# A bank for each of the first three batches at the front of a transformer block, and its feed-forward input in three bf16 parts

## The chip, the cores and the metric

The kernel runs on one core of one Trainium2 chip. The metric is the device time of one execution in microseconds (us). Most executions of a kernel agree within a third of a percent or so of each other; the three runs shown here lie 0.9% apart.

## The reference

Eight sequences of 256 tokens with 128 channels go through a conditioned projection, causal attention with 16 heads and rotary positions, and a conditioned feed-forward block with binarized weights. Cut to what matters:

```python
# x: (8, 256, 128), cond: (8, 64)
styles = cond @ (affine_w / 8).T + affine_b                      # (8, 128)
ws     = weight[None] * styles[:, None, :]
dcoefs = rsqrt(sum(ws * ws, axis=2) + 1e-08)
y      = einsum('blc,oc->blo', x * styles[:, None, :], weight)
y      = clip(y * dcoefs[:, None, :] + bias, -256, 256)

q, k, v = split_heads(y @ Wq.T + bq), split_heads(y @ Wk.T + bk), split_heads(y @ Wv.T + bv)
q, k    = rope(q), rope(k)                                       # 16 heads of 8
att     = softmax(where(tril, einsum('bhqd,bhkd->bhqk', q, k) / sqrt(8), -inf))
x       = x + merge_heads(att @ v) @ Wo.T + bo

U      = (cond @ W_dec + b_dec).reshape(8, 129, 30)
param  = einsum('bik,kj->bij', U, V)                             # (8, 129, 128)
o2     = einsum('bsd,bde->bse', x, param[:, :-1]) + param[:, -1][:, None]
bw1    = mean(abs(w1), axis=1, keepdims=True) * sign(w1)         # (512, 128), w2 alike
h      = gelu(o2 @ bw1.T + b1)
return x + h @ bw2.T + b2
```

## The kernel before

Channels lie on the 128 partitions and tokens along the free dimension, so X is 128 x 2048. Everything is written out by hand: each engine has its own list of steps, every step waits on semaphores, and each engine works its list strictly in order. The order of these lists is what sets the order of the work.

**The front of a batch** turns its 256 tokens into q, k and v: `modulate` (ACT, XM), `y_product` (PE, one f32 product), `demodulate` (ACT), `clip` (DVE, Y), `qk_product` (PE), `take_qk` (ACT, with the biases), the rotary terms `cosine`, `rope_sine` or `sine` and `rope_sum` (DVE for batches 0 and 1, with POOL doing the cosine of batch 1; POOL from batch 2 on), `part1` (ACT) and `split` (POOL; `split_first` on DVE for batch 0), which cut q and k into three bf16 parts. `v_product` and `take_v` make the values. All of PE's products of a front write one PSUM bank, PIN; so `y_product(b)` waits for `take_v(b - 1)`.

**Stacking.** SP stores the parts to a scratch in memory (`store_parts`, lines 257 and 261) and loads them back head by head onto partitions (`stack_rows`, lines 280 to 283, four loads for each half of the heads), so that one product over stacked rows gives scores of f32 accuracy. There are three stack slots, QS and KS. DVE fills the constant rows of slots 0 and 1 (`set_rows`); `copy_rows`, two DMAs on ACT's queue, copies those of slot 0 to slot 2.

**Scores.** A batch's scores are made twice. `scores_for_max` (lines 377 and 379, twelve units, in the banks PSM0 to PSM2) gives DVE the row maxima (`reduce_max`, line 972). `split_max` (DVE), `turn_max` (PE, through PIN) and `take_max` (ACT) make rows of them, which `place_max` (two DMAs, line 290) puts into the stack. Then `scores` (lines 409 to 415, banks PST0 to PST2) gives the transposed scores less their maxima, which ACT exponentiates (line 704).

**Stages.** Stage s runs `scores(s)` and `scores_for_max(s + 1)` in twelve ticks. In between lie the front of batch s + 3, and the end of batch s - 1: `pv` (values, line 432), `take_out`, `turn_out`, `normalise`, `turn_heads`, `take_heads`, `out_product` and `residual`. At the end of stage 4, SP turns the decoded weights around in memory (`turn_decoded`). The front of batches 0 to 2 and `scores_for_max(0)` lie ahead of stage 0.

**Loads.** SP issues CONDAFF, WVEC, X of batch 0, WQKV, ROWSB, ROPE and X of batch 1. ACT issues WDEC, the rest of X, MATS, VDEC, W12 and W12N (`load_bulk`, lines 645 to 650) from its first microsecond on.

**The feed-forward block** takes two batches (a pair p, 512 columns) at a time: `o2_product` (line 543, two f32 products into PIN), `take_o2` (DVE, line 1070, adds the bias and makes the f32 O2), four `h_product` (line 555, f32, signs of w1 as weights), `hidden` (ACT, Gelu, line 813), four `f_product` accumulated in one bank (line 573; the last pair in two halves, line 565), and `finish` (DVE). `o2_product(p)` waits until `take_o2(p - 1)` has read PIN. An f32 product stands in the trace as two MATMUL records; a product of three bf16 parts would be three. `signs` and `mean_magnitudes` (ACT) make the weights and their scale.

## Time and profile before

| | |
|---|---|
| median of three runs | 188.08 us (186.80 to 188.41) |
| profiled execution | 186.44 us, of which the span is 184.6 us |
| busy share of the span | PE 80%, weight loads 57%, DVE 56%, ACT 56%, POOL 32% |
| mean granted clock of TensorE | 0.952 |
| first product, first score product, first scores of stage 0 | 6.98, 36.90, 48.65 us |

The span runs from the first to the last instruction of the profiled execution; its own time has 1.8 us around that. PE's records are pipelined: a record of 0.22 us may start 0.06 us after the one before. The pace of PE is therefore read from starts, or from the chain of waits, where each record counts only from the end of the one before. Engine names: PE is TensorE's products, PEld its weight loads, DVE VectorE, ACT ScalarE, POOL GpSimd, and SPq and ACTq the queues that issue DMAs.

### The profile page before, as it was taken

The numbers are of one execution on the slowest core, as the hardware profiler recorded it, in microseconds if no ns is written. First come the engines' busy times: TensorE is split into PE (matmuls) and PEld (weight loads), VectorE is DVE, ScalarE is ACT, GpSimd is POOL, SyncE is SP. The second block draws the span as 40 slices with busy tenths as digits, with TensorE's granted clock in tenths as the row PEclk, the third lists the DMA queues.
The fourth block names the chain that finished last, engine by engine and source line by source line (L and its number), as shares of the span: only waits on it lengthen the run. The fifth ranks groups of instructions, "written<-read, shape, count | busy, mean of one in ns | idle before, by whom it ended". The sixth has DMA issues, their size and how long they took to land.

```text
span 184.6 us, 4123 instructions
## 1 busy us (share of the span) xinstructions
PE 147.9 (80%) x1574; PEld 105.6 (57%) x1574; DVE 102.5 (56%) x200; ACT 102.5 (56%) x213; POOL 59.1 (32%) x60
## 2 busy tenths in 40 slices
PE   0224890099578999999999999579999999999992
PEld 0202340076466686886886987476889765454461
DVE  0105794086869488587685985764982502050253
ACT  3103354005799599596895976552875767444230
POOL 7000043206849638568388296050000000000000
PEclk9999998557999999999999999978999999999999
DMA  5980078557127354446382283452000000001013
GB/s 190 384 320 0 0 206 212 164 154 113 51 75 174 90 133 75 118 104 108 91 166 68 80 157 90 83 135 47 5 2 5 2 4 0 0 0 57 0 57 114
DMA packets 14801, 17.69 MB, mean 96 GB/s; under 512 B 2166, under 2 KB 12006, under 8 KB 14612
## 3 DMA queue, kind: packets, MB, share of 16 engines
q1 hardware_dynamic: 13830, 13.05, 28.8%
q10 hardware_dynamic: 952, 4.39, 7.4%
q8 instruction: 12, 0.20, 0.5%
q14 instruction: 7, 0.06, 0.1%
HBM read 10.64 MB, written 5.37 MB: 87 GB/s over the span
## 4 chain that ended last, share of the span: by engine, by line
PE 34%; POOL 28%; issue 18%; DMA 8%; ACT 4%; DVE 4%; SPq 3%; POOLq 0%; ACTq 0%
POOL RS L870 8%; PE PST L555 6%; PE PSM L573 6%; DMA X<-xT 5%; POOL REST L884 4%; POOL PARTS L890 4%; POOL RP L878 4%; POOL RC L863 4%; PE POUT L432 3%; ACT PARTS L689 3%; POOL PARTS L887 2%; PE PIN L543 2%; PE PSM L565 2%; PE PSM L555 2%; PE PST L409 2%
## 5 line engine op out<-in xcount | busy, mean ns | idle before, releaser
L972 DVE TENSOR_REDUCE MX<-PSM 128x2 f32<-128x512 f32 (+1 forms) x96 | 61.5, 683 | 30.0 <-PE PSM L379 29.4
L704 ACT ACTIVATE PX<-PST 128x512 f32<-128x512 f32 x96 | 52.2, 591 | 11.5 <-PE PST L410 8.8
L379 PE MATMUL PSM<-KS,QS 128*128 128x128 bf16 x256 | 35.4, 230 | 9.3 <-DMA KS<-parts 9.1
L379 PEld LDWEIGHTS PSM<-KS,QS 128*128 128x128 bf16 x256 | 22.2, 103 | 12.4 <-DMA KS<-parts 9.5
L863 POOL TENSOR_TENSOR RC<-QK,ROPE 128x512 f32<-128x512 f32 x7 | 9.9, 1417 | 47.6 <-ACT QK L682 47.6
L409 PE MATMUL PST<-QS,KS 128*128 128x128 bf16 x128 | 21.3, 221 | 3.7 <-DMA QS<-NM 2.9
L377 PE MATMUL PSM<-KS,QS 65*128 65x128 bf16 x128 | 22.6, 230 | 0.2 <-DVE MX L972 0.2
L432 PE MATMUL POUT<-PX,VA 128*32 128x256 f32 x256 | 20.4, 391 | 1.9 <-ACT PX L704 1.9
L410 PE MATMUL PST<-QS,KS 65*128 65x128 bf16 x128 | 21.3, 221 | 0.0
L682 ACT ACTIVATE QK<-PIN,WVEC 128x256 f32<-128x256 f32 x16 | 6.7, 470 | 16.6 <-PE PIN L353 16.3
L409 PEld LDWEIGHTS PST<-QS,KS 128*128 128x128 bf16 x128 | 12.3, 99 | 5.8 <-DMA QS<-NM 3.7
L870 POOL TENSOR_TENSOR RS<-QK,ROPE 64x512 f32<-64x512 f32 x12 | 15.3, 1279 | 0.9
L377 PEld LDWEIGHTS PSM<-KS,QS 65*128 65x128 bf16 x128 | 12.9, 103 | 2.5 <-DVE MX L972 1.6
L410 PEld LDWEIGHTS PST<-QS,KS 65*128 65x128 bf16 x128 | 12.6, 98 | 1.2
L415 PE MATMUL PST<-QS,KS 128*128 128x128 bf16 x128 | 12.7, 224 | 0.5 <-ACT PX L704 0.5
L435 PE MATMUL POUT<-PX,VA 128*32 128x128 f32 x256 | 12.8, 273 | 0.0
L730 ACT ACTIVATE NM<-PIN 16x256 bf16<-16x256 bf16 x16 | 5.8, 363 | 12.1 <-PE PIN L392 12.1
L435 PEld LDWEIGHTS POUT<-PX,VA 128*32 128x32 f32 x256 | 8.4, 111 | 5.8 <-issue 0.4
L555 PE MATMUL PST<-PX,SG1F 128*128 128x512 f32 x24 | 11.6, 597 | 0.0
L352 PE MATMUL PIN<-Y,WQKV 128*128 128x256 f32 x16 | 6.8, 512 | 5.8 <-DVE Y L941 5.8
L813 ACT ACTIVATE PX<-PST,WVEC,ALPHA 128x512 f32<-128x512 f32 x12 | 9.0, 777 | 4.0 <-PE PST L555 3.8
L573 PE MATMUL PSM<-PX,SG2F 128*128 128x512 f32 x24 | 11.1, 592 | 0.0
(95 smaller groups left out, 233.3 us busy)
## 6 DMA issues: line engine op xcount, KB each, us to landing
parts<-PARTS SPq DMA_DIRECT2D x32, 128.0 KB, 1.9
KS<-parts SPq DMA_DIRECT2D x16, 128.0 KB, 3.9
QS<-parts SPq DMA_DIRECT2D x16, 128.0 KB, 3.9
QS<-parts SPq DMA_DIRECT2D x16, 64.0 KB, 3.6
KS<-parts SPq DMA_DIRECT2D x16, 64.0 KB, 4.1
PX<-wdec ACTq DMA_DIRECT2D x1, 967.5 KB, 4.9
X<-xT ACTq DMA_DIRECT2D x1, 768.0 KB, 7.0
outT<-PX SPq DMA_DIRECT2D x3, 256.0 KB, 2.5
```

What stands on the lines that cost most here:

```text
L377: mm(out[:, at:at + P], QS[s][0:KST, h, q], KS[s][0:KST, h, 0:P], start=True, stop=True)
L379: m = mm(out[:, at:at + P], QS[s][:, h, q], KS[s][:, h, q], start=True, stop=True)
L409: mm(out[:, i * L:i * L + P], KS[s][:, h, 0:P], QS[s][:, h, 0:P], start=True, stop=True)
L410: m = mm(out[:, i * L + P:(i + 1) * L], KS[s][0:KST, h, 0:P], QS[s][0:KST, h, P:L], start=True, stop=True)
L432: mm(POUT[32 * j:32 * j + 32, cols:cols + L], values(b, 0, half, g, j), PX[:, px + g, j * L:(j + 1) * L], start=(g == 0), stop=False, skip ...
L435: m = mm(POUT[32 * j:32 * j + 32, cols + P:cols + L], values(b, 1, half, g, j), PX[:, px + 2, (4 * g + j) * P:(4 * g + j + 1) * P], start= ...
L555: mm(PH[n][:, :], SG1F[:, n * P:(n + 1) * P], O2[:, p % 2, :], start=True, stop=True) \
L573: m = mm(PF[p % 2][:, :], SG2F[:, n * P:(n + 1) * P], HS[p % 2][:, n, :], start=(n == 0), stop=(n == NF - 1))
L704: nc.scalar.activation(PX[:, 6 * (b % 2) + u // 2, 512 * (u % 2):512 * (u % 2) + 512], PST[(12 * b + u) % 3][:, :], ACT.Exp, scale=float(D ...
L863: pool.tensor_tensor(RC[:, :, :], QK[:, :, :], ROPE[:, 0, :].unsqueeze(1).to_broadcast([P, 2, L]), ALU.mult).then_inc(rope_cos, 1)
L870: pool.tensor_tensor(RS[o:o + 64, :, :], QK[a:a + 64, :, :], ROPE[a:a + 64, 1, :].unsqueeze(1).to_broadcast([64, 2, L]), ALU.mult) \
L972: v.tensor_reduce(MX[:, b % 2, t, h0:h0 + nh], PSM[(12 * b + n) % 3][:, :].rearrange("p (h k) -> p h k", h=nh), AX.X, ALU.max) \
```

## The change

It has two parts, and new orders of steps for all engines.

- **Front.** The products of batches 0, 1 and 2 go to PIN, PSM1 and PSM2 (`PFRONT`), so a batch's products wait no more for the batch before it. WDEC and the rest of X are issued by SP behind its seven loads; MATS, VDEC, W12 and W12N are issued by ACT at the start of stage 1 (`load_ffn`). The first half of batch 0's maxima is placed by DMAs on ACT's queue (`place_first_max`) instead of SP's. ACT does `demodulate(0)` ahead of `modulate(1)`, `copy_rows` behind `take_qk(0)`, `signs` in stage 5 and `mean_magnitudes` in stage 6. W12N has its own space.
- **Feed-forward.** `take_o2` makes three bf16 parts of the input: the rounded sum, the rounded rest, and the rest of the rest. `h_product` is three bf16 products of 512 columns with bf16 signs, accumulated in one bank.

```diff
+        W12N = sb("W12N", [P, 2, F])
-        SG1F = sb("SG1F", [P, F])
+        SG1 = sb("SG1", [P, F], BF16)
...
-        O2 = PX[:, 5, :].rearrange("p (s t) -> p s t", s=2)
+        O2P = [PX[:, m, :].bitcast(BF16).rearrange("p (n t) -> p n t", n=4)[:, 0:3, :] for m in (5, 2)]
+        O2R = REST[:, :, :].rearrange("p s t -> p (s t)")
...
+        PFRONT = [PIN, PSM[1], PSM[2]] + [PIN] * (B - SLOTS)
...  SP
             sp.dma_start(X[:, L:2 * L], xT[:, L:2 * L]).then_inc(in_x1, 16)
+            sp.dma_start(WDEC[:, :], wdec).then_inc(in_dec, 16)
+            sp.dma_start(X[:, 2 * L:], xT[:, 2 * L:]).then_inc(in_x, 16)
...
-                if 0 <= s + 1 < B:
+                if 0 < s + 1 < B:
                     place_max(s + 1, 0)
...  PE, y_product (qk_product and v_product write PFRONT[b] as well)
-                else:
-                    pe.wait_ge(v_ready, b)
                 if b >= SLOTS:
+                    pe.wait_ge(v_ready, b if b > SLOTS else 1)
                     pe.wait_ge(m_sb, 2 * (b - SLOTS) + 2)
-                mm(PIN[:, 0:L], WM[:, :], XM[:, b % 2, :], start=True, stop=True).then_inc(y_psum, 1)
+                mm(PFRONT[b][:, 0:L], WM[:, :], XM[:, b % 2, :], start=True, stop=True).then_inc(y_psum, 1)
...  PE, scores_for_max
+                if b == 0 and n in (1, 2):
+                    pe.wait_ge(v_ready, n + 1)
...  PE, order ahead of stage 0
             y_product(0)
             qk_product(0)
-            v_product(0)
             y_product(1)
             decode(0)
+            v_product(0)
             qk_product(1)
+            y_product(2)
+            v_product(1)
             decode(1)
-            v_product(1)
+            qk_product(2)
             decode(2)
-            y_product(2)
             scores_for_max(0, 0)
+            v_product(2)
             scores_for_max(0, 1)
...
             scores_for_max(0, 5)
-            qk_product(2)
             scores_for_max(0, 6)
             scores_for_max(0, 7)
-            v_product(2)
             scores_for_max(0, 8)
             scores_for_max(0, 9)
+            decode(3)
+            turn_max(0, 0)
             scores_for_max(0, 10)
-            turn_max(0, 0)
-            decode(3)
...  PE, in a stage: pv(s-1,0,1) and turn_out(s-1) one unit later, out_product(s-1) at tick 9 (was 6), turn_max(s+1,0) at tick 10 (was 9)
...  PE, h_product
-                pe.wait_ge(o2_ready, 2 * (p + 1))
+                pe.wait_ge(o2_parts, p + 1)
-                mm(PH[n][:, :], SG1F[:, n * P:(n + 1) * P], O2[:, p % 2, :], start=True, stop=True) \
-                    .then_inc(h_psum, 1)
+                for k in range(3):
+                    m = mm(PH[n][:, :], SG1[:, n * P:(n + 1) * P], O2P[p % 2][:, k, :], start=(k == 0), stop=(k == 2))
+                m.then_inc(h_psum, 1)
...  PE, order behind stage 6 (new)
+            scores(7,0) decode_weights turn_max(7,1) scores(7,1) turn_out(6) scores(7,2..4) o2(0) scores(7,5..6) turn_heads(6)
+            scores(7,7..8) out_product(6) o2(1) scores(7,9..10) h(0,0) scores(7,11) pv(7) o2(2) h(0,1..2) turn_out(7) h(0,3)
+            f(0,0) turn_heads(7) h(1,0..1) f(0,1) out_product(7) h(1,2..3) h(2,0) f(0,2..3) o2(3) f(1,0) h(2,1) f(1,1..2)
+            h(2,2..3) f(1,3) h(3,0..2) f(2,0) h(3,3) f(2,1..3) last_f_products
...  ACT, order ahead of stage 0
             load_root()
-            load_bulk()
             modulate(0)
             demodulation_root()
+            demodulate(0)
             modulate(1)
-            demodulate(0)
             take_qk(0)
-            take_v(0)
+            copy_rows()
             demodulate(1)
             part1(0)
+            modulate(2)
             take_qk(1)
-            modulate(2)
-            copy_rows()
+            take_v(0)
+            take_decoded(0)
+            demodulate(2)
             take_v(1)
-            mean_magnitudes()
             part1(1)
-            demodulate(2)
+            take_decoded(1)
             take_qk(2)
-            modulate(3)
+            take_decoded(2)
             take_v(2)
             take_max(0, 0)
-            take_decoded(0)
-            take_decoded(1)
-            take_decoded(2)
+            place_first_max(0)
             take_decoded(3)
             part1(2)
+            modulate(3)
...  ACT, in a stage: load_ffn at stage 1 tick 0, signs at stage 5 tick 3 (was 0, 7), mean_magnitudes at stage 6 tick 0
...  DVE, order ahead of stage 0
             set_rows(0)
+            cosine_first()
             rope_sine(0, 0)
-            cosine_first()
             rope_sine(0, 1)
+            clip(1)
             rope_sum(0)
-            clip(1)
             split_first()
-            set_rows(1)
             rope_sine(1, 0)
+            clip(2)
             rope_sine(1, 1)
             rope_sum(1)
+            set_rows(1)
...  DVE, take_o2
-                    v.tensor_scalar(O2[:, p % 2, i * L:(i + 1) * L], PIN[:, i * L:(i + 1) * L],
-                                    BB[:, b:b + 1], None, ALU.add).then_inc(o2_ready, 1)
+                    v.tensor_scalar(O2P[p % 2][:, 0, cols], PIN[:, cols], BB[:, b:b + 1], None, ALU.add) \
+                        .then_inc(o2_first, 1)
+                for i in range(2):
+                    cols, b = slice(i * L, (i + 1) * L), 2 * p + i
+                    dve.wait_ge(o2_first, 2 * p + i + 1)
+                    v.scalar_tensor_tensor(out=O2R[:, cols], in0=PIN[:, cols], scalar=BB[:, b:b + 1],
+                                           in1=O2P[p % 2][:, 0, cols], op0=ALU.add, op1=ALU.subtract) \
+                        .then_inc(o2_ready, 1)
+                dve.wait_ge(o2_ready, 2 * p + 2)
+                v.tensor_copy(O2P[p % 2][:, 1, :], O2R).then_inc(o2_second, 1)
+                dve.wait_ge(o2_second, p + 1)
+                v.tensor_tensor(O2P[p % 2][:, 2, :], O2R, O2P[p % 2][:, 1, :], ALU.subtract).then_inc(o2_parts, 1)
...  DVE, tail
             take_o2(1)
+            normalise(B - 1)
             take_o2(2)
-            normalise(B - 1)
```

## Rows read from the trace of the kernel before

**Rows 1.** Stages: start:end, length, then busy us (x instructions) of each engine.

```profile
core 0: us, PE busy (x) PEld busy (x) DVE busy (x) ACT busy (x) POOL busy (x), PEclk, DMA share, GB/s
50.60:63.40 12.80, 10.61 (x162) 8.08 (x161) 8.10 (x17) 10.56 (x23) 9.28 (x9) 1.00 0.47 116
76.10:88.80 12.70, 12.28 (x185) 10.13 (x183) 9.54 (x20) 10.04 (x23) 8.02 (x8) 1.00 0.49 110
150.30:175.20 24.90, 24.90 (x109) 12.32 (x110) 5.33 (x11) 12.09 (x17) 0.00 (x0) 1.00 0.03 11
```

**Rows 2.** Timeline of the front: start, length, engine, line, operation, idle before.

```profile
6.98 0.59 PE L332 MATMUL PIN<-CONDAFF 64*128 64x8 f32 x2 [6.98 <-DMA WVEC<-wvecs]
9.07 1.22 PE L344 MATMUL PIN<-XM,WVEC 128*128 128x256 f32 x2
13.96 0.51 ACT L666 ACTIVATE XM<-X,STY 128x256 f32<-128x256 f32 x1 [4.55 <-DMA X<-xT]
14.37 0.55 ACT L674 ACTIVATE Y<-PIN,WVEC,DCO 128x256 f32<-128x256 f32 x1
...
23.74 0.69 DVE L1011 TENSOR_TENSOR PARTS<-REST,PARTS 128x512 bf16<-128x512 f32 x1
24.66 0.94 ACTq L654 DMA_DIRECT2D QS<-QS  x1
26.65 3.57 SPq L281 DMA_DIRECT2D KS<-parts  x1
31.50 0.46 SPq L283 DMA_DIRECT2D KS<-parts  x1
36.90 1.03 PE L379 MATMUL PSM<-KS,QS 128*128 128x128 bf16 x8 [9.14 <-DMA KS<-parts]
39.30 0.32 SPq L280 DMA_DIRECT2D QS<-parts  x1
```

**Rows 3.** DMA issues: count, size of each, median us from issue to landing.

```profile
KS<-parts SPq DMA_DIRECT2D x16, 128.0 KB, 3.9
...
CONDAFF<-condaff SPq DMA_DIRECT2D x1, 72.0 KB, 2.3
WVEC<-wvecs SPq DMA_DIRECT2D x1, 69.5 KB, 5.8
```

**Rows 4.** Timeline of POOL, two of its seven cosine products.

```profile
25.54 2.29 POOL L863 TENSOR_TENSOR RC<-QK,ROPE 128x512 f32<-128x512 f32 x1 [21.64 <-ACT QK L682]
...
43.06 1.27 POOL L863 TENSOR_TENSOR RC<-QK,ROPE 128x512 f32<-128x512 f32 x1 [9.40 <-ACT QK L682]
```

**Rows 5.** Timeline from the first maxima to stage 0.

```profile
42.57 1.29 DVE L972 TENSOR_REDUCE MX<-PSM 128x4 f32<-128x512 f32 x2 [0.73 <-PE PSM L379]
47.27 1.11 DVE L983 SCALAR_TENSOR_TENSOR MP<-MX,MP 128x16 bf16<-128x16 f32 x1
48.65 0.23 PE L409 MATMUL PST<-QS,KS 128*128 128x128 bf16 x1
56.06 0.62 ACT L735 ACTIVATE SG1F<-W 128x512 f32<-128x512 f32 x1
```

**Rows 6.** Chain of waits: start, length, what (PE's pace in two places).

```profile
131.86 0.22 PE PST L415 x4
...
164.87 2.58 PE PST L555 x6
```

**Rows 7.** Groups by form on DVE: busy us, mean ns of one, idle before.

```profile
L1000 DVE SCALAR_TENSOR_TENSOR X<-POUT,WVEC,X 128x256 f32<-128x256 f32 x8 | 3.8, 476 | 5.6 <-PE POUT L460 5.6
...
L1070 DVE TENSOR_SCALAR PX<-PIN,BB 128x256 f32<-128x256 f32 x8 | 3.5, 480 | 9.7 <-PE PST L555 7.2 <-PE PIN L543 2.5
...
L1009 DVE CAST PARTS<-REST 128x512 bf16<-128x512 f32 x1 | 0.4, 428 | 0.0
```

**Rows 8.** Timeline of ACT, in the front and at the start of stage 6.

```profile
26.55 0.30 ACT L742 ACTIVATE PX<-PX 128x128 f32<-128x128 f32 x1
...
129.05 0.37 ACT L730 ACTIVATE NM<-PIN 16x256 bf16<-16x256 bf16 x1 [3.07 <-PE PIN L392]
```

**Rows 9.** The page's granted clock, 40 slices of 4.6 us, tenths of full.

```profile
PEclk9999998557999999999999999978999999999999
```

More of the change, by code:

```diff
@@ L351, in qk_product @@
                     pe.wait_ge(m_sb, 2 * (b - SLOTS) + 2)
-                mm(PIN[:, 0:L], WQKV[:, 0:C], Y[:, b % 2, :], start=True, stop=True)
-                mm(PIN[:, L:2 * L], WQKV[:, C:2 * C], Y[:, b % 2, :], start=True, stop=True) \
+                mm(PFRONT[b][:, 0:L], WQKV[:, 0:C], Y[:, b % 2, :], start=True, stop=True)
+                mm(PFRONT[b][:, L:2 * L], WQKV[:, C:2 * C], Y[:, b % 2, :], start=True, stop=True) \
                     .then_inc(qk_psum, 1)
@@ L510, in _ @@
                         pv(s - 1, 0, 0)
-                        pv(s - 1, 0, 1)
-                    if tick == 3 and tail:
-                        turn_out(s - 1)
                     if tick == 4 and front:
@@ L517, in _ @@
                         turn_heads(s - 1)
-                    if tick == 9:
-                        turn_max(s + 1, 0)
                     scores_for_max(s + 1, tick)
                     if tick == 0 and tail:
+                        pv(s - 1, 0, 1)
                         pv(s - 1, 1, 0)
@@ L527, in _ @@
                         y_product(s + 3)
+                    if tick == 3 and tail:
+                        turn_out(s - 1)
                     if tick == 6 and front:
                         v_product(s + 3)
-                    if tick == 6 and tail:
+                    if tick == 9 and tail:
                         out_product(s - 1)
+                    if tick == 10:
+                        turn_max(s + 1, 0)
                     scores(s, tick)
@@ L582, in _ @@
             pv(B - 2, 1, 1)
+            scores(B - 1, 0)
+            decode_weights()
             turn_max(B - 1, 1)
-            scores(B - 1, 0)
             scores(B - 1, 1)
-            decode_weights()
+            turn_out(B - 2)
             scores(B - 1, 2)
@@ L589, in _ @@
             scores(B - 1, 4)
-            turn_out(B - 2)
+            o2_product(0)
             scores(B - 1, 5)
             scores(B - 1, 6)
-            o2_product(0)
             turn_heads(B - 2)
@@ L596, in _ @@
             scores(B - 1, 8)
[L597 removed]
             out_product(B - 2)
             o2_product(1)
+            scores(B - 1, 9)
+            scores(B - 1, 10)
             h_product(0, 0)
+            scores(B - 1, 11)
             pv(B - 1, 0, 0)
[L602 to L604 removed]
             pv(B - 1, 0, 1)
@@ L731, in take_max, with place_first_max @@
                     .then_inc(m_sb, 1)
+            def place_first_max(half):
+                act.wait_ge(m_sb, half + 1)
+                for part in range(2):
+                    act.dma_start(QS[0][MROW + part:MROW + part + 1, 8 * half:8 * half + 8, :],
+                                  NM[8 * part:8 * part + 8, half, :]).then_inc(m_rows[0][half], 16)
             def signs():
                 act.wait_ge(in_ffn, 32)
-                nc.scalar.activation(SG1F[:, :], W12[:, 0, :], ACT.Sign).then_inc(sign_ready, 1)
+                nc.scalar.activation(SG1[:, :], W12[:, 0, :], ACT.Sign).then_inc(sign_ready, 1)
                 nc.scalar.activation(SG2F[:, :], W12[:, 1, :], ACT.Sign).then_inc(sign_ready, 1)
@@ L785, in _ @@
                 for tick in range(12):
+                    if tick == 0 and s == 6:
+                        mean_magnitudes()
+                    if tick == 0 and s == 1:
+                        load_ffn()
                     if tick == 0:
@@ L791, in _ @@
                         demodulate(s + 3)
+                    if tick == 3 and s == 5:
+                        signs()
                     if tick == 4 and front:
                         take_qk(s + 3)
-                    if tick == 5 and tail:
+                    if tick == 6 and tail:
                         take_heads(s - 1)
-                    if tick == 6 and front:
+                    if tick == 7 and front:
                         take_v(s + 3)
-                    if tick == 7 and s == 0:
-                        signs()
-                    if tick == 8 and s + 4 < B:
+                    if tick == 7 and s + 4 < B:
                         modulate(s + 4)
-                    if tick == 9:
+                    if tick == 10:
                         take_max(s + 1, 0)
@@ L1054, in _ @@
                         clip(s + 3)
-                    if tick == 3 and tail:
+                    if tick == 4 and tail:
                         normalise(s - 1)
```

73 lines of the change are left out of this document (35 added, 38 removed).

## The prediction

> **What bounds the kernel now.** I read the table of stages first, because one average over the kernel hides three different limits [rows 1]. In a middle stage such as 76.1 to 88.8 us PE is busy 12.28 of 12.70 us; in the last stretch (150.3 to 175.2) it is busy without a break. DVE and ACT have room in both. So from about 63 us on PE sets the pace, and a change there pays only what it takes off PE.
>
> Before that the limit is another one. The timeline of the front shows a chain of waits for loads [rows 2]: the first product waits 6.98 us for WVEC; y_product(0) runs from 9.07 to 10.29, but its demodulation starts only at 14.37, because ACT works in order and stands 4.55 us in modulate(1), whose half of X lands at 13.9. Then come rope and split of batch 0 until its last part is done at 24.43 (23.74 + 0.69). The stack loads follow, and the first score product of the kernel (line 379) starts at 36.90. The reader should see in this group that no engine is the bound up to there: it is load order, then 12.5 us of stores and loads. Stage 0 starts with the first scores at 48.65 [rows 5].
>
> **The front: loads and ACT's order.** The change takes MATS, VDEC, W12 and W12N (1.29 MB) out of the first 14 us and puts WDEC and the rest of X behind the first seven loads on SP, so nothing competes with those seven. CONDAFF landed 2.3 us after its issue, WVEC, right behind it, 5.8 [rows 3]. I give WVEC CONDAFF's time: 6.98 - (5.8 - 2.3) = 3.5 us. That is an estimate with ends of 3.5 and 6.98. The other small loads (X of batch 0, WQKV, ROWSB, ROPE, X of batch 1) then land before their users by the same arithmetic; each is issued within half a microsecond to one of the one before.
>
> With demodulate(0) ahead of modulate(1), the demodulation starts right after y_product(0): 14.37 becomes 10.4, less 3.5 is 6.9. From the demodulation to the last part took 24.43 - 14.37 = 10.1 us; nothing in that stretch is made faster, set_rows(0) stays under take_qk, and clip(1) comes between (0.3 us), against 0.65 us that part1(0) stood behind demodulate(1). Last part of batch 0: 17.0 us, 7.4 earlier.
>
> From the last part to the first score product took 12.5 us. Of this I see contention: copy_rows, 1.26 MB on ACT's queue, is issued at 24.66; SP's second stack load, at 26.65, takes 3.57 us to issue where a free one takes 0.46; the fourth is issued at 31.50 and the product starts 5.4 us later, where such a load lands in 3.9 [rows 2, 3]. In the change copy_rows goes out behind take_qk(0), at about 10.5 us, with some 7 us before the stores end. A clean passage is: stores landing about 2 us after the last part, three more issues of 0.46, then 3.9, so 7.3 to 8. First score product: 17.0 + 7.7 = 24.7 us instead of 36.90, **-12.2 us**. If all contention stays, it is 30; if WVEC keeps its 5.8 us, 28.2; the best end is 23.5.
>
> **The PSUM banks and batch 1.** Batch 0's own chain never waited for PIN, so the banks don't give those 12.2 us; they decide whether stage 0 can use them. Stage 0 also needs batch 1 stacked. Before, y_product(1) waited for take_v(0), and batch 1's stack loads were issued from 39.30 us on [rows 2]. With own banks qk_product(1) comes at about 14.4 us (by the cold durations of the same products), rope and part 1 of batch 1 are done at about 21, and POOL's split (3.1 us) at 24 to 25. SP then has eight stack issues of batch 0 ahead of it (0.46 each, done at 22.5) and stores batch 1 without waiting; half 0 of its stack lands at about 32.5. That is 2 us before stage 0 wants it, a cover that is thin.
>
> A price on it: set_rows(1), two copies on DVE, moves from rope_sine(1) to behind rope_sum(1), beside POOL's split(1). Where POOL's product ran beside such copies it took 2.29 us instead of 1.27 [rows 4], so 1.0 us for one collision, at most 2.4 for both copies. I take 1.0, inside the 2 us of cover, so nothing on the path. Trainium skill, "SBUF — State Buffer", "Who interferes with whom": a DVE copy in a two-port mode and a GpSimd instruction exclude each other, and the second waits for the first to end. By that rule this move would cost up to the length of both copies, 2.4 us, and the path up to 0.4 us; the row agrees with its sign.
>
> **From the first score product to stage 0** took 48.65 - 36.90 = 11.75 us. Of it qk_product(2), now done earlier, held up DVE's maxima 0.73 us, and one small DVE instruction took 1.11 us instead of 0.2 beside POOL [rows 5]; against this v_product(2) now stands between the first two score products, and the third waits for take_v(2), about 1 us together in place of 0.7. I take **-1.0 us** (0 to -2). ACT now issues the DMAs of the first maxima itself (two, about 1.3 us), ahead of take_decoded(3), part1(2) and modulate(3): all are done before the last maximum.
>
> **Stage 0 and the later stages.** The two sign activations (0.62 us each [rows 5]) leave a stage in which ACT was busy 10.56 of 12.80 us. At most -1.24; since batch 2's stack loads are then the next thing late, by my layout within half a microsecond, I take **-0.7**. The four loads moved to the start of stage 1 occupy ACT's queue: four issues of 0.4 to 1 us, 2.3 in all (the copy's issue took 0.94 [rows 2]). ACT idles there while PE works on values, so I take **+0.3** (0 to 2.3). The signs now fall into stage 5 and mean_magnitudes (five sums with their read-outs, 2.0 us from 26.55 in the front) into the start of stage 6, where ACT sat idle 3.07 us [rows 8]: nothing, and up to 2.6 if two table loads come with it. The other moves inside a stage (turn_max, turn_out, out_product and normalise one to three ticks later, one group of values behind the maxima) take nothing off PE and put no new wait on it that I can find; SP gets its maxima one tick (1 us) later with about 2 us in hand. I count 0, with 1.5 us either way.
>
> **The tail.** Each first feed-forward product was two f32 passes of 512 columns: 2.58 us for six, 0.43 each, 0.86 per product [rows 6]. bf16 with 512 columns isn't in the trace. Four bf16 products of 128 columns took 0.22 us in all, at full clock [rows 6], so 512 columns should take 0.22; the upper end is the f32 pass, 0.43. Three parts: 0.66 instead of 0.86, saving 0.20 for each of 16, **-3.2 us** (-3.4 if each takes 0.215; +6.9 if 0.43).
>
> DVE pays for it. take_o2 was two instructions of 0.44 to 0.48; it becomes two of these, two like the residual (0.476) and a cast (0.428) [rows 7] and a subtraction (0.69, as at 23.74 [rows 2]): 3.0 us instead of 0.9, four times. PIN is free for the next o2_product after the first four (1.9 us). Queued behind them on DVE are residual(6), normalise(7) and finish(0). I laid PE's new order out from decode_weights with these durations: h_product(0,0) finds its parts some 0.4 us before its turn, batch pair 2 has 1.7 us in hand, pair 3 2.3. So all of it stays hidden, and PE goes from decode_weights to the last product in 38.2 us instead of 41.4.
>
> **Sum.** -12.2 - 1.0 - 0.7 + 0.3 - 3.2 = -16.8 us against the profiled execution, which took 186.44 us (span 184.6, 1.8 around it): 169.6. The median of the three runs is 188.08, 1.6 above that execution, so I forecast **171.3**. The own range of this case is 166 to 176.
>
> **Rivals.**
> 1. Contention stays: copy_rows, WDEC and X on their queues still run when the stores and stack loads go, the first score product is at 30. For it: the copy took part in everything between 24.7 and 36. Against: it starts 7 us ahead of the stores. 5.3 us less: 176.6.
> 2. The banks don't bring batch 1 forward enough (the change doesn't do what it says): stage 0 starts with the late stack of batch 1. Had only batch 0 moved, batch 1's half stack would come at about 44.7 and the start at 44.9, 3.8 us earlier instead of 13.2. Half-way between is some 180. For it: POOL's and DVE's collisions and the cover of 2 us; against: every producer of batch 1 moves forward by 8 us or more.
> 3. DVE becomes the tail's bound: the added 2.1 us stand in front of PE for each of four pairs, +8.4: 179.7. For it: the 0.4 us at the first pair; against: the later pairs.
> 4. Slower: the clock. Where PE had been idle 9 us its granted clock fell to half of full, 1.2 GHz, for two slices of the page (37 to 46 us), and it was full again from 51 [rows 9]. The new front leaves PE idle once more ahead of the scores. In stages in which PE is the bound a microsecond at 1.2 GHz does half the work; to lose the 16.8 us and another 2, it has to stay there some 38 us longer than before, three stages: 190 to 192. Against it: after those 9 us idle it came back while PE was only fed by DVE.
>
> **Chances.** Forecast 0.65, rival 1 0.14, rival 2 0.07, rival 3 0.07, rivals 2 and 3 together (about 188) 0.03, rival 4 0.04. The range takes in rivals 1 to 3 and the unknown bounds: 166 to 180. A change of 1% is about what this kernel's runs can tell (186.8 to 188.41). Faster by over 1% 0.93, within 1% 0.03, slower 0.04.
>
> **What would show it.** Right: line 332's successor starts near 3.5 us; demodulate(0) ahead of modulate(1), near 7; first score product 24 to 26; first scores of stage 0 near 35.5; middle stages 12.7 us as before; h products 0.66 us apart with no wait for DVE. Wrong: a first score product behind 28 (contention); PE waiting for batch 1's stack at stage 0; PE waiting for the third part in the tail; granted clock of one half inside stages 1 to 4; ACT waiting for loads at stage 1.

## The result, and the profile after

The changed kernel took 175.06 us (median of four runs, 174.84 to 176.40); the kernel before took 188.25 (186.80 to 189.22) beside it. The ratio is 0.932, with a 95% interval of 0.924 to 0.940. Medians here are of all runs of a kernel; a ratio leaves out the runs that are over 1.5% longer than the fastest of their kernel, and of the kernels below, two (signs late, no copy) were profiled in such a longer run. The forecast was 171.3, with a range of 166 to 180: the time lies inside the range, 3.8 us above the forecast.

The profiled execution of the changed kernel took 174.84 us with a span of 173.0. The one before had 186.44 and 184.6, so between these two the change is worth -11.6 us, where the sum of the prediction said -16.8. That is the difference to be explained. Each step by the landmark that the prediction used:

| step | before | after | change | predicted |
|---|---|---|---|---|
| first product | 6.98 | 3.21 | | 3.5 |
| demodulate(0) | 14.37 | 6.99 | | 6.9 |
| last part of batch 0 done | 24.43 | 16.68 | | 17.0 |
| first score product | 36.90 | 26.87 | -10.0 | -12.2 |
| from there to stage 0's first scores | 11.75 | 10.37 | -1.4 | -1.0 |
| stage 0, to take_max(1,1) | 14.01 | 14.10 | +0.1 | -0.7 |
| stage 1, to take_max(2,1) | 12.90 | 14.17 | +1.3 | +0.3 |
| stages 2 to 4 | 38.18 | 38.21 | 0.0 | 0 |
| stage 5 | 15.31 | 15.75 | +0.4 | 0 |
| stage 6, to decode_weights | 10.68 | 10.38 | -0.3 | 0 |
| from decode_weights to the end of the span | 44.9 | 43.15 | -1.7 | -3.2 |

take_max(s,1) is the read-out of the second half of a batch's maxima on ACT, one near the start of every stage, and so a good mark.

The front, by the timeline of the changed kernel (start, length, engine, line, operation, idle before); it answers to [rows 2]:

```profile
3.21 0.59 PE L339 MATMUL PIN<-CONDAFF 64*128 64x8 f32 x2 [3.21 <-DMA WVEC<-wvecs]
...
6.99 0.56 ACT L681 ACTIVATE Y<-PIN,WVEC,DCO 128x256 f32<-128x256 f32 x1 [1.27 <-PE PIN L350]
...
10.18 1.41 ACTq L655 DMA_DIRECT2D QS<-QS  x1
...
11.62 0.59 ACTq L656 DMA_DIRECT2D KS<-KS  x1
...
14.79 1.98 SPq L264 DMA_DIRECT2D parts<-PARTS  x2
...
15.99 0.69 DVE L1028 TENSOR_TENSOR PARTS<-REST,PARTS 128x512 bf16<-128x512 f32 x1
...
16.81 2.66 SPq L268 DMA_DIRECT2D parts<-PARTS  x2
...
22.29 0.34 SPq L287 DMA_DIRECT2D QS<-parts  x1
...
26.87 0.51 PE L387 MATMUL PSM<-KS,QS 128*128 128x128 bf16 x4 [5.10 <-DMA KS<-parts]
...
37.24 0.29 PE L417 MATMUL PST<-QS,KS 128*128 128x128 bf16 x1 [0.66 <-DMA QS<-NM]
```

The reader should see that up to the last part (15.99 + 0.69) everything came as laid out, and that the next step did not: the stores took until 22.29, 5.6 us behind the last part, before the stack loads could go. The copy was issued at 10.18 and 11.62. The DMA issues (count, size, median us from issue to landing) confirm the first estimate: WVEC now lands like CONDAFF, 2.0 against 5.8 [rows 3].

```profile
KS<-parts SPq DMA_DIRECT2D x16, 128.0 KB, 3.7
...
W12N<-w12n ACTq DMA_DIRECT2D x1, 512.0 KB, 6.6
...
CONDAFF<-condaff SPq DMA_DIRECT2D x1, 72.0 KB, 1.8
WVEC<-wvecs SPq DMA_DIRECT2D x1, 69.5 KB, 2.0
```

The stages, by stretches of the changed kernel (columns as in [rows 1]); the first is most of stage 1, the second as long as a middle stage, the third lies ahead of decode_weights, the fourth begins with it, the last is the feed-forward block:

```profile
core 0: us, PE busy (x) PEld busy (x) DVE busy (x) ACT busy (x) POOL busy (x), PEclk, DMA share, GB/s
...
50.00:63.00 13.00, 11.18 (x164) 9.30 (x157) 9.79 (x19) 10.06 (x22) 8.32 (x8) 1.00 0.74 198
...
75.80:88.50 12.70, 12.27 (x186) 10.04 (x182) 9.52 (x21) 9.93 (x23) 8.06 (x7) 1.00 0.44 107
...
117.00:130.00 13.00, 12.79 (x225) 10.23 (x224) 9.12 (x20) 9.29 (x26) 0.00 (x0) 1.00 0.01 4
130.00:141.00 11.00, 10.94 (x98) 9.09 (x103) 6.79 (x16) 7.61 (x15) 0.00 (x0) 0.84 0.01 3
141.00:166.00 25.00, 24.89 (x139) 13.06 (x134) 10.77 (x21) 14.19 (x20) 0.00 (x0) 1.00 0.06 22
```

Stage 1 (50 to 63) leaves PE idle for 1.8 of 13 us while the DMA engines are 0.74 busy; a middle stage is as it was. From 130 to 141 PE is busy without a break, but the mean granted clock is 0.84: the work takes longer, not the waits. The chain of waits (start, length, what) shows both, and the stall in stage 5:

```profile
48.54 0.64 ACT PARTS L696
...
53.47 3.88 DMA QS<-NM
57.40 0.23 PE PST L417
...
105.16 2.60 DMA decoded<-UDEC
...
109.31 1.76 DMA QS<-NM
...
134.33 1.81 PE PIN L551 x4
...
138.23 0.86 PE PIN L551 x4
...
144.27 1.24 PE PST L564 x5
...
148.32 0.65 PE PST L564 x3
```

The last row is one of the new feed-forward products: 0.65 us for its three parts, 0.215 each. The row before it is two products, of whose six parts five have records. An o2_product takes 1.81 us at 134.3 and 0.86 at 138.2. The granted clock on the profile's page shows why; in slices of 4.3 us, two of them between 129.8 and 138.4 stand at 8 and 7 tenths, where the kernel before had full clock [rows 9]:

```profile
PEclk9999996987999999999999999969998799999999
```

DVE's new take_o2 for the first pair (the first two rows are two instructions each):

```profile
136.18 0.88 DVE L1088 TENSOR_SCALAR PX<-PIN,BB 128x256 bf16<-128x256 f32 x2 [2.04 <-PE PIN L551]
136.97 0.87 DVE L1093 SCALAR_TENSOR_TENSOR REST<-PIN,BB,PX 128x256 f32<-128x256 f32 x2
137.88 0.43 DVE L1097 CAST PX<-REST 128x512 bf16<-128x512 f32 x1
...
138.34 0.69 DVE L1099 TENSOR_TENSOR PX<-REST,PX 128x512 bf16<-128x512 f32 x1
```

From 136.18 to 139.03 it is 2.9 us, where 3.0 was forecast, and no product waits for DVE's third part.

### The profile page after: what moved, and what is told of

The parts are those of the page before. It is cut to its first block, busy times and chain, and to the rows that moved or that the text cites. A ratio compares the mean times of both kernels' runs of the same rounds, so it can differ in the third digit from the quotient of the medians.

```text
span 173.0 us, 4167 instructions
## 1 busy us (share of the span) xinstructions
PE 146.1 (84%) x1587; PEld 106.7 (62%) x1590; DVE 110.1 (64%) x216; ACT 102.9 (59%) x213; POOL 59.6 (34%) x60
## 4 chain that ended last, share of the span: by engine, by line
PE 36%; POOL 22%; issue 12%; DMA 11%; DVE 5%; ACT 5%; SPq 5%; ACTq 1%; POOLq 0%; DVEq 0%
PE PSM L582 6%; POOL RS L887 6%; PE PST L564 4%; POOL REST L901 4%; POOL PARTS L907 4%; PE POUT L440 3%; DMA QS<-NM 3%; DVE MX L989 3%; POOL RC L880 3%; POOL RP L895 3%; PE PIN L551 3%; ACT PARTS L696 3%; DMA parts<-PARTS 2%; POOL PARTS L904 2%; PE PSM L387 2%
## 5 line engine op out<-in xcount | busy, mean ns | idle before, releaser
L417 PE MATMUL PST<-QS,KS 128*128 128x128 bf16 x128 | 22.6, 229 | 4.8 <-DMA QS<-NM 4.8
L418 PE MATMUL PST<-QS,KS 65*128 65x128 bf16 x128 | 22.6, 229 | 0.0
L880 POOL TENSOR_TENSOR RC<-QK,ROPE 128x512 f32<-128x512 f32 x7 | 9.4, 1336 | 32.7 <-ACT QK L689 32.7
L417 PEld LDWEIGHTS PST<-QS,KS 128*128 128x128 bf16 x128 | 12.9, 103 | 6.9 <-DMA QS<-NM 5.3
L418 PEld LDWEIGHTS PST<-QS,KS 65*128 65x128 bf16 x128 | 13.1, 103 | 1.9 <-issue 0.5
L423 PE MATMUL PST<-QS,KS 128*128 128x128 bf16 x128 | 13.0, 227 | 0.0
L901 POOL TENSOR_TENSOR REST<-RP,PARTS 128x512 f32<-128x512 f32 x7 | 8.3, 1192 | 11.6 <-ACT PARTS L696 11.6
L443 PEld LDWEIGHTS POUT<-PX,VA 128*32 128x32 f32 x256 | 8.3, 110 | 5.5
L582 PE MATMUL PSM<-PX,SG2F 128*128 128x512 f32 x24 | 11.6, 592 | 0.0
L423 PEld LDWEIGHTS PST<-QS,KS 128*128 128x128 bf16 x128 | 8.9, 102 | 1.6 <-ACT PX L711 0.4
L440 PEld LDWEIGHTS POUT<-PX,VA 128*32 128x32 f32 x256 | 6.2, 109 | 4.8 <-ACT PX L711 3.4
```

Of the source, the lines that this page charges most:

```text
L417: mm(out[:, i * L:i * L + P], KS[s][:, h, 0:P], QS[s][:, h, 0:P], start=True, stop=True)
L418: m = mm(out[:, i * L + P:(i + 1) * L], KS[s][0:KST, h, 0:P], QS[s][0:KST, h, P:L], start=True, stop=True)
L423: m = mm(out[:, i * P:(i + 1) * P], KS[s][:, h, P:L], QS[s][:, h, P:L], start=True, stop=True)
L440: mm(POUT[32 * j:32 * j + 32, cols:cols + L], values(b, 0, half, g, j), PX[:, px + g, j * L:(j + 1) * L], start=(g == 0), stop=False, skip ...
L443: m = mm(POUT[32 * j:32 * j + 32, cols + P:cols + L], values(b, 1, half, g, j), PX[:, px + 2, (4 * g + j) * P:(4 * g + j + 1) * P], start= ...
L582: m = mm(PF[p % 2][:, :], SG2F[:, n * P:(n + 1) * P], HS[p % 2][:, n, :], start=(n == 0), stop=(n == NF - 1))
```

## The experiments

Twelve kernels ran. Ratios are to the kernel before on the same chip (its median was 188.7 to 189.8 us there), with 95% intervals. The mark of stage s is the start of take_max(s,1) in the profiled execution, of which there is one for each kernel; where marks and ratio disagree, the ratio counts.

**Front alone.** The changed kernel with the f32 products and the old take_o2, in the new orders of steps.

```diff
-                for k in range(3):
-                    m = mm(PH[n][:, :], SG1[:, n * P:(n + 1) * P], O2P[p % 2][:, k, :], start=(k == 0), stop=(k == 2))
-                m.then_inc(h_psum, 1)
+                mm(PH[n][:, :], SG1F[:, n * P:(n + 1) * P], O2[:, p % 2, :], start=True, stop=True) \
+                    .then_inc(h_psum, 1)
```

> The changed kernel with the feed-forward products as they were: f32 O2 made by two instructions of DVE, one f32 product (two passes of 512 columns) each; the new order stays. Theory A (the tail is bound by PE and DVE's three parts are hidden): 16 products of 0.86 instead of 0.645 us, so 3.4 us more than the changed kernel, about 178.5 us, and the distance from decode_weights to the last product 43.2 instead of 39.8 us. Theory B (half of the gain is given back to DVE's longer preparation or to the order): 1.7 us more, about 176.8 us.

Measured: 179.52 us, ratio 0.957 (0.946 to 0.967). From decode_weights to the end it takes 46.6 us, where the changed kernel takes 43.15: 3.45 us, which is 16 products times (0.86 - 0.645). The granted clock fell at the same place in both. Theory A holds: the parts are worth what their rate says, in the new order.

**Parts alone.** The kernel before with the three parts, in its old order of steps (the diff above turned round).

> The kernel before with only the feed-forward input in three bf16 parts, in the old order of steps. Theory A: 3.4 us less than before, about 184.8 us. Theory B (the old order puts h_product(0,0) right behind o2_product(1), and take_o2(2) ahead of normalise on DVE, so PE waits for the third part): a wait of 1 to 2 us at two places, so 0 to 1.5 us less than before, 186.7 to 188.2 us.

Measured: 188.23 us, ratio 0.997 (0.992 to 1.002): no change that the runs can tell. Theory B holds. From decode_weights to the end it takes 44.2 us instead of 44.9. The timeline of the tail shows whom DVE's longer work holds up:

```profile
149.59 1.13 PE L547 MATMUL PIN<-X,WB 128*128 128x256 f32 x4 [0.27 <-DVE REST L1081]
...
161.31 0.42 DVE L999 TENSOR_TENSOR ON<-POUT,RL 128x256 f32<-128x256 f32 x1
161.79 0.20 PEld L459 LDWEIGHTS POUT<-MATS,ON 128*128 128x128 f32 x2 [1.96 <-DVE ON L999]
161.79 0.44 PE L459 MATMUL POUT<-MATS,ON 128*128 128x128 f32 x2 [1.13 <-DVE ON L999]
```

normalise(7) stands behind take_o2(2) on DVE there, and turn_heads(7) waits 1.13 us for it; the first h_product starts 8.1 us behind decode_weights instead of 7.3. The new order alone gives nothing either: with f32 products the tail takes 46.6 us (Front alone), about 45.4 without the 1.2 us that the lower clock costs there (see below), against 44.9 in the old order. Both together take 42.0 us at full clock (Old loads). So the parts pay only in the new order of the tail.

**Old loads.** Banks, orders and parts stay; WDEC, X, MATS, VDEC, W12 and W12N go out on ACT at its start again.

```diff
+            load_bulk()
             modulate(0)
...
-                    if tick == 0 and s == 1:
-                        load_ffn()
```

> The changed kernel with all bulk loads issued by ACT at the start, as before; banks and orders stay. Theory A (the front's gain comes from the loads' place): the first product waits for WVEC until 7 us again, so demodulate(0) at 10.4 and the last part of batch 0 at about 20 us, the first score product at 30 instead of 26.9; the wait of 1.3 us in stage 1 goes; about 177 us. Theory B (the banks and orders give it alone): the first score product stays near 27, and without the wait in stage 1 the time is 173.8 us.

Measured: 177.45 us, ratio 0.945 (0.938 to 0.953). The first product is at 7.1 and the first score product at 30.96, 4.1 later than in the changed kernel; Theory A. What it gives besides is a tail at full clock:

```profile
PEclk9999999559999999999999999969999999999999
```

From decode_weights to the end it takes 42.0 us against 44.9 before, -2.9, near the -3.2 of the prediction. The changed kernel takes 1.1 more.

**Loads alone.** The kernel before with the loads moved as in the change, ACT's order of the two first batches, and W12N's own space; one bank, f32 products.

```diff
+            sp.dma_start(WDEC[:, :], wdec).then_inc(in_dec, 16)
+            sp.dma_start(X[:, 2 * L:], xT[:, 2 * L:]).then_inc(in_x, 16)
...
-            load_bulk()
             modulate(0)
...
-            modulate(1)
             demodulate(0)
+            modulate(1)
```

> The kernel before with only the loads moved as in the change (WDEC and the rest of X on SP behind its seven loads, the feed-forward loads at the start of stage 1), demodulate(0) ahead of modulate(1), and signs and mean_magnitudes in stages 5 and 6; one bank for all fronts, old orders otherwise, f32 feed-forward. Theory A (stage 0 needs batch 1 too, and its front waits for the bank): first score product at about 27 to 28, but the maxima's bank PIN and qk(2) in the middle of the scores hold stage 0 back to 41 to 43 us (changed kernel 37.1, before 48.9); time 182 to 184 us. Theory B (banks worth nothing): stage 0 at 38 us, time 178 us, 3.4 us above the changed kernel for the f32 products.

Measured: 183.21 us, ratio 0.975 (0.969 to 0.982). The last part of batch 0 is at 16.78 as in the change, but the copy still goes out behind it, at 17.66, and SP's next stack loads take 2.60 and 2.21 us to issue. First score product 29.11, mark of stage 0 at 41.55 instead of 37.08: Theory A. This kernel lacks the new orders as well as the banks, so what the banks give by themselves was not measured.

**Loads spread.** In the changed kernel, W12 is loaded at the start of stage 2 and W12N at that of stage 3.

```diff
-                    if tick == 0 and s == 1:
-                        load_ffn()
+                    if tick == 0 and 1 <= s <= 3:
+                        load_ffn(s)
```

> The changed kernel with the feed-forward loads spread: MATS and VDEC at the start of stage 1, W12 at that of stage 2, W12N at that of stage 3. Theory A (1 MB on ACT's queue delays the tiny DMA of the maxima of batch 1: 3.88 instead of 1.76 us, and that holds stage 1): stage 1 takes 12.9 instead of 14.2 us and the time falls by 1.3 us, to 173.8. Theory B (any load at a stage's start costs it the same): the wait moves to stages 2 and 3, 0.6 us each, and the time stays at 175.

Measured: 172.90 us, ratio 0.919 (0.910 to 0.928). Stage 1 lasts 12.74 us instead of 14.17, stage 2 12.73. Theory A in stage 1: the bulk in flight cost it its 1.3 us, for stage 2 now has the issue of W12 at its start and is no longer than before. The rest of the 2.2 us by which this median is below the change's has another source: in this execution the tail kept full clock, 42.0 us instead of 43.15.

**Copy behind batch 1's stack loads, on SP.** This frees the first stores of the copy.

```diff
...  ACT, ahead of stage 0
-            copy_rows()
...  SP, behind the stack loads of batch 1
+                if s + 2 == 1:
+                    copy_rows()
```

> The changed kernel with the copy of the constant rows (1.26 MB) issued by SP behind the stack loads of batch 1, instead of by ACT behind take_qk(0). Theory A (the copy holds up batch 0's stores, which landed 5.6 us after the last part): they land about 2 us after it, the first score product comes at 23.3 instead of 26.9, stage 0 about 3.4 us earlier, time 171.7. Theory B (batch 1's stack is the next thing late): the first score product comes at 23.3, but stage 0 waits for batch 1 and gains 1 to 1.5 us only, 173.6 to 174.

Measured: 178.33 us, ratio 0.948 (0.938 to 0.958), worse than the change. The first score product comes at 23.03 and the mark of stage 0 at 33.64, 3.4 earlier; then stage 0 takes 19.3 us. PE's waits there (us in total, times, longest) say for what:

```profile
PE PST L424 <- DMA QS<-NM: 5.6, 1, 5.6
```

The two DMAs that place the first maxima, 4 KB each, were issued at 30.36 on ACT's queue; the copy was issued at 30.90 and 31.91 on SP's. Neither theory had that: the copy's bulk was moved from one transfer's way into another's. Not all of the 5.6 us is the copy's: without any copy (No copy, below) PE waits 2.4 us at this place, beside the stack loads of batch 1.

**Signs late.** In the changed kernel, part1 behind the last exponent in all stages.

```diff
-                    if tick == 11 and front:
-                        part1(s + 3)
                     exponent(s, tick)
+                    if tick == 11 and front:
+                        part1(s + 3)
```

> The changed kernel with part1 of the next front behind the last exponent of its stage instead of ahead of it, in every stage: the exponent waits no more for POOL's rope_sum (1.0 us of ACT idle in each of stages 0 to 4), and PE's values no more for that exponent. Theory A: 0.4 to 1.0 us off each of five stages, 2 to 5 us in all, 170 to 173. Theory B (the middle stages are PE's, only stage 0 waits for it): 1 us off stage 0, nothing after, 174.

Measured: 173.55 us, ratio 0.914 (0.903 to 0.926). Stages 2 to 4 last 12.11, 12.48 and 12.10 us instead of 12.7, but stages 0, 1 and 5 last 15.3, 15.9 and 17.6 instead of 14.3, 14.2 and 15.75 (all by the marks). In stage 0 the clock was at its lower level from 35.7 to 42.5 us, in stage 1 a DMA of the maxima took 5.17 us in the chain beside the four loads, in stage 5 PE waits 4.1 us for the maxima's rows. By the ratio the kernel is 3.4 us below the change, inside Theory A's 2 to 5; this profile alone, of an execution of 175.28 us, doesn't show that the middle stages' gain is lost again.

**The three together** (spread, copy on SP, signs late).

> The last three edits together. Theory A (the three waits lie one behind the other): their gains add up, 1.3 + 3.4 + 2 us, 168.4. Theory B (they hide one another, as stage 0 then waits for batch 1): no better than the best of the three by more than 1.3 us.

Measured: 175.81 us, ratio 0.926 (0.910 to 0.942). Stage 0 lasts 18.4 us for the reason above, PE waiting 6.3 us for the first maxima. The edits don't add.

**No copy.** The constant rows of slot 2 are made from the rows in SBUF by DVE (QS) and ACT (KS).

```diff
-                act.dma_start(QS[2][MROW + 2:, :, :], QS[0][MROW + 2:, :, :]).then_inc(third_set, 16)
-                act.dma_start(KS[2][MROW:, :, :], KS[0][MROW:, :, :]).then_inc(third_set, 16)
+            v.tensor_copy(QS[2][:, :, :], ROWSQ.unsqueeze(1).to_broadcast([P, H, L])).then_inc(third_set, 1)
...
+                nc.scalar.activation(KS[2][:, :, :], ROWSK.unsqueeze(1).to_broadcast([P, H, L]), ACT.Copy) \
+                    .then_inc(third_set, 1)
```

> The third slot's constant rows are made by DVE and ScalarE from the rows in SBUF, instead of by the two DMAs that copy them out of the first slot. Theory A (the copy's traffic is what held batch 0's stores until 5.6 us after the last part; without it they land about 2 us after it): first score product at about 23.3 instead of 26.9, and the whole time about 3.4 us below the changed kernel's 175.1, so near 171.7. Theory B (the stores were held by the copy, but the next thing is late instead: batch 1's stack, or the two fills on DVE and ScalarE that now stand ahead of the first scores and the first maxima): stage 0 begins earlier but the time is 173.5 to 175.

Measured: 173.48 us, ratio 0.911 (0.905 to 0.917), below the changed kernel's interval. The chain of waits of this kernel, from the last part to the first score product:

```profile
16.22 0.70 DVE PARTS L1028
16.94 1.81 DMA parts<-PARTS
18.76 0.34 SPq L287
...
20.07 3.64 DMA KS<-parts
23.75 0.40 PE PSM L387 x4
```

The stores land 1.8 us after the last part, and the first score product comes at 23.75, 6.8 us after it, where the prediction had counted 7.3 to 8 for a clean passage. So the copy is what held the stores; that part of both theories is shown. By the ratio the kernel is 4.0 us below the change, nearer to Theory A's 3.4. The profiled execution, 174.21 us, shows Theory B's late stack as well: the mark of stage 0 is 2.9 us earlier, but PE waits 1.6 us for batch 1's stack and 2.4 us for the maxima's rows (0.4 and 0.7 in the changed kernel), and stage 0 lasts 15.9 us instead of 14.3. The maxima's two DMAs were issued at 30.88 and 32.15, while the stack loads of batch 1, issued from 27.80 to 30.94, were landing; that these made them late is argued, not shown.

**Spread, and signs late in stages 0 to 3 alone.**

> The four loads of the decoder and the feed-forward layer at the starts of stages 1, 2 and 3, and the three sign parts of a batch behind the last exponent in stages 0 to 3 only. Theory A (the two savings stand at different places: 2.2 us by the spread loads, and in stage 0 about 1 us, in stages 1 to 3 about 0.3 to 0.6 us each, by the signs behind the exponents, while stage 5 does not grow as it did when the signs were late in all stages): about 170.5. Theory B (what the late signs give in one stage, the next takes back, since the row sums and stacks of the next batch start later): no better than the spread loads alone, 172.9.

Measured: 173.34 us (171.04 to 174.12), ratio 0.914 (0.907 to 0.921). The profiled execution took 171.0 and shows stage 0 at 13.0 us (14.3), stage 1 at 12.7 (14.2) and stage 3 at 12.1 (12.7), which is Theory A; the median is Theory B's. With runs 3 us apart the two are not told apart.

**These two and no copy.**

> The three edits together: no copy of the rows by DMA, spread loads, late signs in stages 0 to 3. Theory A (they stand at different places, and add): about 3 us below the kernel with the last two alone, so near 167.5. Theory B (what the earlier front gives is lost in stage 0 to batch 1's stack): 170 to 171.

Measured: 169.03 us, ratio 0.894 (0.891 to 0.898). 4.3 us below the kernel without the last edit by the medians, 3.8 by the ratios: Theory A in time. The profiled executions don't bear it out: the mark of stage 0 is 4.3 us earlier (33.35 against 37.67), that of stage 7 only 1.6 (128.03 against 129.67), and stage 0 takes 14.7 us instead of 13.0, as in Theory B. The other kernel's execution was the fastest of its four; how much of the earlier front is kept isn't settled.

**Decoded rows turned early.** As the last one, and SP stores the decoded rows in stage 1 and loads them back in stage 2.

```diff
-                if s == B - 4:
-                    turn_decoded()
+                if s in (1, 2):
+                    turn_decoded(s - 1)
```

> As the last one, and the decoded rows are stored to the scratch in stage 1 and loaded back in stage 2 instead of both at the end of stage 4, where SyncE waits for the store ahead of the next batch's work. Theory A (that wait is the 3 us by which stage 5 is longer than its neighbours, and TensorE's clock then no longer falls in the tail): 3 to 4.5 us less than the kernel without this edit, near 163.5. Theory B (stage 5 is long for another reason, the last batch's sign rows on GpSimd or the change of slots): at most 1 us less.

Measured: 164.98 us, ratio 0.877 (0.871 to 0.882), 4.05 below the last one by the medians and 3.4 by the ratios: Theory A in time. PE's waits in the stretch of stage 5 (99 to 119 us), first without this edit, then with it:

```profile
PE PST L417 <- DMA QS<-NM: 3.5, 1, 3.5
PE POUT L463 <- DVE ON L1016: 0.4, 2, 0.2
```

```profile
PE POUT L441 <- ACT PX L715: 0.4, 1, 0.4
PE POUT L464 <- DVE ON L1017: 0.4, 2, 0.2
PE PST L418 <- DMA QS<-NM: 0.2, 1, 0.2
```

The wait of 3.5 us is gone, and with it the stretch at a lower clock that followed it (104.8 to 113.1 us in the last one). Stage 5 lasts 10.8 us instead of 16.4; stage 3, into which the turning back reaches, 14.0 instead of 12.2. The second half of Theory A is wrong: the granted clock still falls in the tail (124 to 128 us).

## Why the prediction was right, and where it was wrong

**The front's loads and ACT's order: right.** First product 3.21 for 3.5, demodulate(0) 6.99 for 6.9, last part of batch 0 16.68 for 17.0.

**The passage from the last part to the first scores: the term of -12.2 measured -10.0.** The step that failed is that copy_rows, going out "at about 10.5 us, with some 7 us before the stores end", would be out of their way. It went out at 10.18 and 11.62, but did not end in that time: WDEC and X were still in flight, and from 9 to 16 us the DMA engines were 0.99 busy. So the stores landed 5.6 us behind the last part instead of 2. Without the copy the passage is 6.8 us, a little better than the "7.3 to 8" of the prediction. The contention that I gave to rival 1 was there with 2.5 of its 5.3 us. The Trainium skill, "DMA: Bandwidth & Descriptors", "Issuing engines are not separate DMA queues", says that DMAs of different issuing engines run on the same 16 DMA engines and interleave; the trace agrees: stores on SP's queue took 4.13 us in the chain beside the copy on ACT's, and 1.81 without it.

**The banks and batch 1: right in the main.** Stage 0 began when batch 0's maxima were there, and waited 0.4 us for batch 1's stack, which the prediction had with 2 us of cover. The collision came where it was looked for:

```profile
21.80 1.41 POOL L901 TENSOR_TENSOR REST<-RP,PARTS 128x512 f32<-128x512 f32 x1 [2.33 <-ACT PARTS L696]
22.11 2.18 DVE L953 COPY KS<-ROWSB 128x4096 bf16<-128x4096 bf16 x1
...
23.30 1.47 POOL L904 TENSOR_SCALAR PARTS<-REST 128x512 bf16<-128x512 f32 x1
```

Elsewhere in this kernel these three take 1.15, 1.22 and 0.62 us. POOL lost 1.1 us, for which the prediction had 1.0, and it was hidden. DVE lost 1.0 as well, which was not counted. The Trainium skill, "SBUF — State Buffer", "Who interferes with whom", lets whichever of the two comes first hold the port pair for its whole instruction; the rows fit it: the copy ends 1.1 us behind the end of POOL's first product, and POOL's second 0.5 us behind the end of the copy. The 2.4 us that the prediction worked out from it as an upper end were not reached on POOL.

**Stage 0: the term of -0.7 measured +0.1.** The signs left, but the stage ends by another wait: ACT stands 1.01 us for POOL's row sum in part1(3), at 48.54, and the last exponent behind it keeps PE waiting 1.0 us for values. The prediction had looked for the next lateness in batch 2's stack loads. POOL's first step of batch 3, the cosine, starts a chain of which the signs were no part. Its start in the kernel before, in the changed kernel and in that with old loads:

```profile
54.48 1.28 POOL RC L863
```

```profile
43.15 1.28 POOL RC L880
```

```profile
47.45 1.29 POOL RC L879
```

From there to the mark of stage 1 it is 8.2 us in all three. In the four kernels with part1 behind the exponent and the loads spread it is 7.0, so 1.2 us was there to be had. From the first scores to the cosine it is 5.83 us before, 5.91 in the change and 5.38 with old loads. The change ran its first ticks of stage 0 at the lower clock level, 1.2 GHz, from about 37.3 to 40.7 us, right behind a stretch in which PE had been idle more than busy (35 to 37 us); the kernel before and the one with old loads had full clock there. The stretch in the changed kernel (columns as in [rows 1]):

```profile
37.00:40.00 3.00, 2.76 (x20) 2.40 (x21) 1.38 (x2) 2.32 (x4) 2.77 (x3) 0.54 0.45 127
```

In four kernels whose low stretch went on for longer, 4.3 to 6.5 us from the first scores (no copy, the two built on it, signs late), it is 6.2 to 6.9 us to the cosine. So about half a microsecond of the miss is the clock that rival 4 had named for the front, and that the sum put at nothing. Rival 4 read [rows 9] a slice late, too: the two slices at half clock are 32.3 to 41.5 us.

**Stage 1: the term of +0.3 measured +1.3.** The prediction priced the four loads as issues on ACT's queue and wrote their traffic off. The traffic is what cost: the DMA that places a half of the maxima took 3.88 us in the chain where it takes 1.76 in stage 5, and SP stood 3.6 us until batch 3's parts were stored, so that the stack loads behind them went out at 58.1 instead of 54.6 us (loads spread). PE's waits from 47 to 66 us, the middle one being that of stage 0:

```profile
PE PSM L387 <- DMA KS<-parts: 1.2, 1, 1.2
PE POUT L440 <- ACT PX L711: 1.0, 1, 1.0
PE PST L417 <- DMA QS<-NM: 0.6, 1, 0.6
```

With the loads spread, both waits for DMAs are gone and the stage has its 1.4 us back.

**The later stages: right**, stages 2 to 4 to 0.03 us. Stage 5's stall was in both kernels: PE waits 2.9 us there before and 3.5 after, and neither the change nor the prediction touched it.

**The tail: the term of -3.2 measured -1.7.** Each of its prices held: 0.215 us a part, 2.9 us for take_o2, no wait of PE for DVE. 3.45 us is the difference that the parts make in the new order. What failed is that PE keeps full clock. The granted clock fell to its lower level, 1.2 GHz, from about 132.8 to 136.2 us, 3 us behind the start of decode_weights, and o2_product(0) took twice its time there; PE had been busy for 12.79 of the 13.00 us from 117 to 130, and without a break from there on. Rival 4 had the clock in the front and in the stages, behind idle PE, not here. Of the fourteen profiled executions of this study six show the fall at this place (this one, the front alone, the two with the copy on SP, no copy, and the last) and eight, the kernel before among them, do not. Ten of them have the same tail of parts in the new order: from decode_weights to the end of the span it is 43.15 to 43.26 us in the five with the fall and 41.94 to 42.04 in the five without (old loads, spread, signs late, and spread with late signs, with and without the copy): 1.2 us. What sets it off is open, and with one profile of each kernel it isn't shown that the change does.

The sum of what was measured, -10.0 - 1.4 + 0.1 + 1.3 + 0.4 - 0.3 - 1.7, is the -11.6 of the two spans. Against the forecast, the contention and the loads cost 2.2 + 1.0, stage 0 0.8, the clock in the tail 1.2; the new order of the tail cost about half a microsecond, of which the parts, 3.45 us for 3.2, gave half back. That the median came within 3.8 us where the sum was off by 5.2 is luck: the forecast added the 1.6 us by which the median before was above its profiled execution, and after the change that distance was 0.2. One figure of rival 2 is wrong as well: with its start 9.4 us later than the forecast's the time is 180.7, and half-way 176, not 180; no run came to it.

## What to carry to other kernels

A bulk transfer is priced by who waits for a small one beside it, not by the microsecond of its issue: here each place to which 1.3 MB was moved made a smaller transfer late by 2 to 4 us, until the bulk was made on an engine instead or cut into stages with room. A cheaper product pays only if the engine that prepares its input is given a place in the order: the same parts were worth 3.45 us in the new order and 0.7 us of the tail, within the noise of the whole, in the old one. And read the stages that a change doesn't touch, too: the longest wait left in a middle stage, 3.5 us behind a store that nobody needed yet, was worth as much as the feed-forward part of the change.

## What the runs showed of the hardware

- A DMA of 4 KB took 1.76 us in the chain with the DMA engines 0.16 busy (109.3 to 111.1 us), and 3.88 with 1.3 MB of loads in flight and the engines 0.79 busy (53.4 to 57.4). Beside a copy of 1.26 MB, issued half a microsecond behind it on another queue, such DMAs held PE up for 5.6 us, of which 2.4 were there without the copy.
- TensorE's granted clock fell to its lower level, 1.2 GHz, from 132.8 to 136.2 us, where PE had not been idle, and a product in that stretch took 1.81 us instead of 0.86; five other kernels with the same tail kept full clock and ended it 1.2 us sooner.
- When DVE's copies and POOL's products met, both took longer: 2.18 for 1.22 us and 1.47 for 0.62.
